# Gathering each chunk of edges once and copying it to the ring for every step that uses it

**Profiler page.** How to read it: one execution, slowest core, us unless ns; L and a number is a source line. 1 busy time by engine, 2 the same in 40 slices (tenths; PEclk the granted TensorE clock), 3 DMA queues, 4 the chain that set the end, 5 groups by cost and what they waited for, 6 DMA issues and landing times.

```text
span 6470.6 us, 170540 instructions
## 1 busy us (share of the span) xinstructions
PE 4658.5 (72%) x33358; PEld 3972.0 (61%) x33359; DVE 4967.9 (77%) x14638; ACT 4069.0 (63%) x10772; POOL 4216.8 (65%) x4619
## 2 busy tenths in 40 slices
PE   7766666697666666976666679766666797666676
PEld 6656555576655665766665567665555676655663
DVE  6677777776777777777777777777777778777777
ACT  3466666645666666456666654666666547666665
POOL 1577777526777775277777743777777347777774
PEclk9888888898888888988888889888888898788877
DMA  6433333353333333533333335333333353333332
GB/s 219 145 108 106 107 107 107 89 237 108 107 107 107 107 106 99 235 100 107 107 107 107 108 119 216 101 107 107 107 107 107 140 195 102 106 106 107 106 107 61
DMA packets 305707, 782.53 MB, mean 121 GB/s; under 512 B 105615, under 2 KB 138740, under 8 KB 304532
## 3 DMA queue, kind: packets, MB, share of 16 engines
q0 software_dynamic: 196080, 535.69, 28.4%
q1 hardware_dynamic: 109092, 241.62, 9.9%
HBM read 572.56 MB, written 195.88 MB: 119 GB/s over the span
## 4 chain that ended last, share of the span: by engine, by line
PE 29%; DVEq 22%; issue 18%; DVE 17%; POOL 7%; DMA 4%; ACT 2%; ACTq 1%; POOLq 0%; SPq 0%
DVEq L1475 7%; POOL rows L567 7%; DVEq L1465 6%; PE ps L705 5%; PE ps L867 4%; PE ps L900 4%; DMA rows<-table,idx_now 3%; PE ps L905 3%; PE ps L729 3%; DVEq L287 3%; PE ps L716 3%; PE ps L699 2%; DVE prod L1459 2%; DVE oh L1352 2%; DVE wmsg L1436 1%
## 5 line engine op out<-in xcount | busy, mean ns | idle before, releaser
L567 POOL DMA_INDIRECT rows<-table,idx_now x4085 | 3958.6, 969 | 1383.4 <-issue 1140.2
L1017 ACT ACTIVATE prod<-iota_n,dloc 128x128 bf16<-128x128 f32 x6240 | 1983.4, 389 | 21.0 <-issue 1.8
L899 PE MATMUL ps<-zeros,identb 128*128 128x132 bf16 x2080 | 517.6, 249 | 1441.2 <-DVE wmsg L1436 1207.9
L867 PE MATMUL ps<-qn,ohT 128*128 x8320 | 1446.1, 328 | 81.3 <-issue 62.8
L867 PEld LDWEIGHTS ps<-qn,ohT 128*128 128x128 f32 x8320 | 1266.7, 232 | 161.5 <-issue 143.4
L899 PEld LDWEIGHTS ps<-zeros,identb 128*128 128x128 bf16 x2080 | 226.6, 109 | 1615.1 <-issue 1478.9
L1022 ACT ACTIVATE ohf<-prod,ones 128x512 f32<-128x512 bf16 x1040 | 750.6, 722 | 717.2 <-PE ps L905 630.1
L900 PE MATMUL ps<-wmsg,ohf 128*128 128x132 f32 x4160 | 1122.4, 358 | 0.0
L905 PE MATMUL ps<-wmsg,ohf 128*128 128x132 f32 x4160 | 979.2, 324 | 0.0
L1432 DVE TENSOR_TENSOR wmsg<-rows,weight 128x512 f32<-128x512 f32 x980 | 680.1, 694 | 332.9 <-issue 308.0
L1459 DVE TENSOR_TENSOR prod<-ps,rows 128x512 f32<-128x512 f32 x1040 | 715.1, 688 | 259.1 <-DMA rows<-table,idx_now 126.2
(11 more groups left out here) (169 smaller groups left out, 5582.5 us busy)
## 6 DMA issues: line engine op xcount, KB each, us to landing
table<-rows SPq DMA_DIRECT2D x245, 768.0 KB, 3.3
stage<-table SPq DMA_DIRECT2D x8320, 1.0 KB
rows<-table,idx_now POOLq DMA_INDIRECT x4085
rows<-in_node_type SPq DMA_DIRECT2D x5, 2613.0 KB, 10.6
rows<-stage SPq DMA_DIRECT2D x65, 128.0 KB
rows<-in_node_type SPq DMA_DIRECT2D x5, 512.0 KB, 4.4
out<-h SPq DMA_DIRECT2D x3, 704.0 KB
idx_row<-row_of SPq DMA_DIRECT2D x65, 0.5 KB
```

Source lines behind the costliest of these rows:

```text
L567: pool.indirect_dma_start(out=rows[:, slot, j, :], out_offset=None, in_=table, in_offset=bass.IndirectOffsetOnAxis(ap=idx_now[:, half, c:c ...
L867: last = pe.matmul(ps[:, 2 + b, j * P:(j + 1) * P], ohT[:, b, j, :], qn[:, at(ts[j]), :].rearrange("p a c -> p (a c)"), start=True, stop=True)
L899: pe.matmul(bank[:, AW:2 * AW], identb[:], zeros[:], start=True, stop=True)
L1017: act.activation(squares[:, turn % 2, j * P:(j + 1) * P], iota_n[:], ACT.Square, bias=dloc[:, at(4 * q + j)], scale=-1.0)
```

**Starting point.**

| what | value |
| --- | --- |
| median of the timed runs | 6477.25 us (6472.73 to 6480.11) |
| span of the profiled execution | 6470.6 us |
| PE busy | 4658.5 us (72%) |
| DVE busy | 4967.9 us (77%) |
| ACT busy | 4069.0 us (63%) |
| POOL busy | 4216.8 us (65%) |
| DMA queue of GpSimd (software) | 196080 packets, 535.69 MB, 28.4% of the 16 engines |
| DMA queue of the sync engine | 109092 packets, 241.62 MB, 9.9% |
| chain that ended last | PE 29%, DVEq 22%, issue 18%, DVE 17%, POOL 7%, DMA 4% |

**Reference program.**

```python
k = typed_linear(x, ntype, Wk).reshape(n, H, HD)      # H = 4 heads of HD = 32
q = typed_linear(x, ntype, Wq).reshape(n, H, HD)
v = typed_linear(x, ntype, Wv).reshape(n, H, HD)
kw = typed_linear_heads(k[src], etype, att)
a = jnp.sum(kw * q[dst], axis=-1) * pri[:, etype].T / np.sqrt(HD)
amax = jax.ops.segment_max(a, dst, num_segments=n)
ae = jnp.exp(a - amax[dst])
w = ae / jax.ops.segment_sum(ae, dst, num_segments=n)[dst]
m = typed_linear_heads(v[src], etype, msg) * w[:, :, None]
h = jax.ops.segment_sum(m, dst, num_segments=n).reshape(n, D)
return typed_linear(h, ntype, Wa) * alpha + x * (1 - alpha)
```

**Patch.** GpSimd gathers each of the 782 chunks of a layer once, into the twelve places of a new tile `chunk`, in an unrolled loop; place k modulo 12 is free again when the copies of the last step that used it have landed (`s_step`, waited for against a value loaded from `copied_by`). After each gather is issued it waits for the landing of the gather two before and counts it in `s_landed`. The sync queue loads, for each quad, the places and the needed landings of its four steps into registers, waits for the ring's place and the landings, and issues for each step a copy of 128 x 1 KB from `chunk` to the ring; after each issue it waits for the landing of the copy two before and counts it in `s_step`. VectorE waits for `s_step` alone. The gathers by the sync queue row by row, `stage`, and the double buffer of indices `idx_now` are gone. The four tables in `plan` are computed once, ahead of the layers. To make room, `seg_cap` and `lane_cap` (bf16) become signs in int8, multiplied by BIG where a softmax uses them.

```diff
-            def gather_rows(l, turn):
-
-                hold(sp, s_irow, l * (TURNS * 16) + turn * 16 + 16)
-                for g in range(GROUPS):
...
-            def to_ring(l, turn):
...
+            def in_ring(l, q, j):
+
+                sp.wait_ge(s_copy[j], (l * (QUADS if j < LAST_STEPS else QUADS - 1) + q + 1) * 16)
+                sp.sem_inc(s_step, 1)
 
             def edges_(l):
...
+                def body(q, slot, use, n):
+                    if beyond(q):
+                        return
+                    _, places = nc.values_load_multi_w_load_instructions(
+                        place_of[:, at(4 * q, 4)], engines=[mybir.EngineType.SP], min_val=0,
+                        max_val=(PLACES - 1) * ROW,
+                        skip_runtime_bounds_check_because="a step's place is its chunk modulo the places")
+                    _, needed = nc.values_load_multi_w_load_instructions(
+                        landed_by[:, at(4 * q, 4)], engines=[mybir.EngineType.SP], min_val=1, max_val=SP_,
+                        skip_runtime_bounds_check_because="a step's chunk counts from 0")
+                    if not is_first(q, RING):
+
+                        hold(sp, s_wm, l * QUADS + q - (RING - 1))
+                    if isinstance(q, int) and q == FREE_SLOTS:
+
+                        hold(sp, s_qn, l * TILES + TILES)
+                    for j in range(LAST_STEPS if is_last(q, QUADS) else 4):
+                        hold(sp, s_landed, l * CHUNKS + needed[j])
+                        sp.dma_start(rows[:, slot, j, :], chunk[:, at(places[j], ROW)]).then_inc(s_copy[j], 16)
+                        if j >= 2:
+                            in_ring(l, q, j - 2)
+                        elif not is_first(q):
+                            in_ring(l, q - 1, j + 2)
+                positions(sp, body)
+                for j in range(LAST_STEPS):
+                    in_ring(l, QUADS - 1, j)
...
+            def landed(l, k):
+
+                uses = -(-(CHUNKS - k % PLACES) // PLACES)
+                pool.wait_ge(s_gath[k % PLACES], (l * uses + k // PLACES + 1) * 16)
+                pool.sem_inc(s_landed, 1)
+
             def edges_(l):
-                def body(q, slot, use, n):
-                    if beyond(q):
-                        return
-                    if not is_first(q, RING):
-
-                        hold(pool, s_wm, l * QUADS + q - (RING - 1))
-                    half = slot // BQ
...
-                    for j in (range(1, STEPS - 4 * (QUADS - 1)) if is_last(q, QUADS) else
-                              range(1, 4) if slot == RING - 1 else range(4)):
-                        c = 4 * (slot % BQ) + j
-                        pool.indirect_dma_start(
-                            out=rows[:, slot, j, :], out_offset=None, in_=table,
-                            in_offset=bass.IndirectOffsetOnAxis(ap=idx_now[:, half, c:c + 1], axis=0)
-                        ).then_inc(s_gath[slot], 16)
-                positions(pool, body)
+                for k in range(CHUNKS):
+                    if k >= PLACES:
+                        if k % 4 == 0:
+                            _, freed = nc.values_load_multi_w_load_instructions(
+                                copied_by[:, k - PLACES:min(k - PLACES + 4, CHUNKS)],
+                                engines=[mybir.EngineType.Pool], min_val=1, max_val=STEPS,
+                                skip_runtime_bounds_check_because="the steps of the chunks up to one are 1 to STEPS")
+                        hold(pool, s_step, l * STEPS + freed[k % 4])
+                    place = (k % PLACES) * ROW
+                    pool.indirect_dma_start(
+                        out=chunk[:, place:place + ROW], out_offset=None, in_=table,
+                        in_offset=bass.IndirectOffsetOnAxis(ap=idx[:, k:k + 1], axis=0)
+                    ).then_inc(s_gath[k % PLACES], 16)
+                    if k >= 2:
+                        landed(l, k - 2)
+                landed(l, CHUNKS - 2)
+                landed(l, CHUNKS - 1)
...
@@ -1365,11 +1380,12 @@
-                        dve.tensor_copy(seg_now[:], seg_cap[:, at(n), :].rearrange("p a c -> p (a c)"))
+                        dve.tensor_scalar(seg_now[:], seg_sign[:, at(n), :].rearrange("p a c -> p (a c)"), BIG, None,
+                                          ALU.mult)
...
@@ -1454,12 +1464,7 @@
                         dve.wait_ge(s_qe, l * QUADS + q + 1)
-                        if slot < RING - 1:
-                            dve.wait_ge(s_gath[slot], (l * (QUADS // RING) + use) * 64 + 64)
-                        else:
-                            landed = 16 * (STEPS - 4 * (QUADS - 1) - 1) if is_last(q, QUADS) else 48
-                            dve.wait_ge(s_gath[slot], l * LAST_PLACE + use * 48 + landed)
-                            dve.wait_ge(s_side, (l * (QUADS // RING) + use) * 16 + 16)
+                        dve.wait_ge(s_step, l * STEPS + (STEPS if is_last(q, QUADS) else 4 * q + 4))
```

More of the change, by code:

```diff
@@ L30 @@
 I32 = mybir.dt.int32
-U8 = mybir.dt.uint8
+I8 = mybir.dt.int8
+U16 = mybir.dt.uint16
 ALU = mybir.AluOpType
@@ L45 @@
 SP_ = 4 * QUADS
-LAST_PLACE = 48 * (QUADS // 16 - 1) + 16 * (STEPS - 4 * (QUADS - 1) - 1)
-GROUPS = 8
-GROUP = P // GROUPS
+LAST_STEPS = STEPS - 4 * (QUADS - 1)
+PLACES = 12
 BS, BQ = 32, 8
 BLOCKS = QUADS // BQ
-TURNS = BLOCKS // 2
 assert BLOCKS * BQ == QUADS and BS * H == P and BS == 4 * BQ
@@ L69, in gnn @@
     table = nc.dram_tensor("table", (TILES * P * ET, ROW), F32, kind="Internal").ap()
-    table_bytes = table.rearrange("(o n) c -> o (n c)", o=1).bitcast(U8)
     table_tiles = table.rearrange("(t p e) c -> t p (e c)", p=P, e=ET)
@@ L90, in gnn @@
         pick = sb("pick", [P, 2, 4])
-        idx = sb("idx", [P, SP_], I32)
+        idx = sb("idx", [P, CHUNKS], I32)
         dloc = sb("dloc", [P, SP_])
[L94 to L98, removed]
+        plan = sb("plan", [P, SP_], U16)
+        tile_of = plan[0:1, :]
+        place_of = plan[32:33, :]
+        copied_by = plan[64:65, 0:CHUNKS]
+        landed_by = plan[96:97, :]
+        seg_sign = sb("seg_sign", [P, BLOCKS, P + 1], I8)
+        lane_sign = sb("lane_sign", [P, BLOCKS, P], I8)
         join = sb("join", [H, SP_ + 1], BF16)
@@ L131, in gnn @@
         wmsg = sb("wmsg", [P, 2, 4, AW])
-        stage = sb("stage", [P, ROW])
-        idx_row = sb("idx_row", [1, P], I32)
+        chunk = sb("chunk", [P, PLACES * ROW])
         score = sb("score", [P, 2, P])
@@ L212, in gnn @@
         s_h = sem("h_updated")
[L213 to L217, removed]
+        s_gath = [sem(f"gathered{i}") for i in range(PLACES)]
+        s_landed = sem("chunks_landed_in_order")
+        s_copy = [sem(f"step_copied{j}") for j in range(4)]
+        s_step = sem("steps_in_ring_in_order")
         s_oh = [sem(f"onehot_ready{i}") for i in range(2)]
@@ L287, in tiles_of @@
             _, ts = nc.values_load_multi_w_load_instructions(
-                tile_of[0:1, at(4 * q, 4)], engines=[engine], min_val=0, max_val=TILES - 1,
+                tile_of[:, at(4 * q, 4)], engines=[engine], min_val=0, max_val=TILES - 1,
                 skip_runtime_bounds_check_because="a step's tile counts the tiles 1..TILES-1 that began before it")
@@ L354, in gnn @@
         step_chunk = flat[:, 13312 + SP_:13312 + 2 * SP_]
+        begun = flat[:, 13312 + 2 * SP_:13312 + 3 * SP_]
         def prep_arrays():
-            return ((dst_f.rearrange("p (k c) -> p k c", k=CB), 0),
-                    (idx_f.rearrange("p (k c) -> p k c", k=CB), 1))
+            return (dst_f.rearrange("p (k c) -> p k c", k=CB), idx_f.rearrange("p (k c) -> p k c", k=CB))
         def steps_of(kb):
@@ L431, in types_load @@
                              ).then_inc(s_types2, 16)
-            def index_row(turn):
-                sp.dma_start(idx_row[:], row_of[:, at(turn)]).then_inc(s_irow, 16)
-            def gather_rows(l, turn):
-                hold(sp, s_irow, l * (TURNS * 16) + turn * 16 + 16)
-                for g in range(GROUPS):
[L441 to L448, removed]
@@ L450, in to_ring @@
-            def to_ring(l, turn):
[L452 to L459, removed]
-            def edges_(l):
[L462 to L470, removed]
+            def in_ring(l, q, j):
+                sp.wait_ge(s_copy[j], (l * (QUADS if j < LAST_STEPS else QUADS - 1) + q + 1) * 16)
+                sp.sem_inc(s_step, 1)
@@ L547, in _ @@
             pool.drain().then_inc(s_pool0, 1)
-            pool.memset(seg_cap[:], -BIG)
+            pool.memset(seg_sign[:], -1)
             pool.drain().then_inc(s_pool0, 1)
+            def landed(l, k):
+                uses = -(-(CHUNKS - k % PLACES) // PLACES)
+                pool.wait_ge(s_gath[k % PLACES], (l * uses + k // PLACES + 1) * 16)
+                pool.sem_inc(s_landed, 1)
             def edges_(l):
-                def body(q, slot, use, n):
-                    if beyond(q):
-                        return
-                    if not is_first(q, RING):
```

(71 more changed lines are left out.)

**Forecast.** GpSimd's gathers were taken to bound the edge stage narrowly; dropping below the other engines' 77.8 us a turn gains 115 us, less 25 us for the longer way and DMA traffic: 6477 - 90 = 6387 us, range 6280 to 6620.

**Outcome.** The kernel now needs 26.5% more time.

The changed kernel takes 8191.59 us (median, 8188.69 to 8201.53) against 6478.26 us: 1.265 times the time before, 95% interval 1.264 to 1.267. It is 1713 us slower.

A forecast was written before the change was run, and what follows sets the result against it.

The forecast's parts named there:

- GpSimd sets the pace before, with 1.25 us a gather, and the other engines have 77.8 us a turn: Edge stage: GpSimd narrowly the slowest, 63 gathers or 78.6 us a turn, falling to 75.1 us, below the others' 77.8 us.
- 115 us of forecast gain: Edge stage: 2.1 us saved in about eleven of thirteen turns over five layers, before 25 us is taken off.
- A quad needs two register loads of 0.345 us on the sync queue: Sync queue: two loads of 0.345 us and four copies of 0.50 us issue make 2.7 us a quad.
- The rest of the stream fits: 4.5 us a quad in all: Sync queue: with register and semaphore work and landing waits, 4.5 us a quad, against the 4.86 us VectorE needs.
- the in-order count two copies behind: Sync queue: it waits for a copy's landing, about 2.5 us, with only two more copies behind it.
- The added waits and register loads on GpSimd hide behind a running gather: GpSimd, edge stage: the additions cost nothing visible, as the one wait per quad does, so gathers stay at 1.25 us.
- The slower case: copies at 5.2 us a quad, 6690 us: Sync queue: copies and in-order waits take 5.2 us a quad, 0.2 us more over 1040 quads, near 6690 us; slower 0.33.

**Why the prediction was wrong.**

The prediction was 6387 us, a gain; measured were 8191.59 us. The main cause is that the sync queue, through which every step now goes, became the slowest path: 6.49 us a quad of four copies, where the kernel before needed 4.86 to 4.99 us. The largest part of the loss is one thing that the change did beside its idea: its tables are unsigned 16-bit, and a load of such values into registers takes 0.20 us a value. With the tables in 32 bits, and nothing else changed but a mask on two waits, the kernel took 7371 us, 820 of the 1713 us less. These 820 us are from the loads of all four queues that read the tables; the share of the sync queue's loads alone was not separated. Most of the rest, 640 us, came back when GpSimd no longer had to wait for a landing only two gathers behind.

**GpSimd sets the pace before, with 1.25 us a gather, and the other engines have 77.8 us a turn.** Only partly borne out. The gathers did stay at 0.97 us, and there are 4% fewer. The 1.25 us left out part of the idle time: all 1383.4 us before 4085 gathers make it 1.31 us. And in the kernel before GpSimd too waited for a free place in the ring, that is for VectorE's weighing (us, times, longest):

```profile
POOL rows L567 <- DVE wmsg L1436: 140.9, 440, 7.1
```

VectorE waited 126.2 us, 112 times, for rows, so each of the two held the other back. And with 32-bit tables and all three loosenings (loads for four quads, copies counted four behind, GpSimd's landings three behind), when VectorE waited only 65.7 us for rows instead of 126.2, the kernel still took 6533.59 us, 0.7% more than before. The 115 us of forecast gain never showed; what set the pace there was not separated.

**A quad needs two register loads of 0.345 us on the sync queue.** This step failed, as the price was taken from VectorE's load of a 32-bit table. Measured were 1.306 and 1.017 us, 2.32 us instead of 0.69 us. The profile before had a nearer row that was not used, the sync queue's own load of sixteen 32-bit values at 1.23 us, and the change itself turns the 32-bit table of tiles into an unsigned 16-bit one, in a line that the diff above leaves out. The type is the cause, not the queue, the partition or the traffic: in 32 bits, in the same partitions and beside the same copies, the loads took 0.541 and 0.462 us; and in the kernel before, with only the table of tiles made 16-bit, VectorE's loads went from 0.344 to 0.948 us and the time from 6475.61 to 6866.20 us.

The Trainium skill, Runtime: NRT & Kernel Launch, Instruction fetch mechanics, puts a `TENSOR_LOAD` of registers, which that page describes as a load from HBM, at about 200 ns a register. The 16-bit loads from on-chip memory come to the same, 0.20 us a value; the 32-bit ones do not, at 0.056 us a value (0.462 us for four, 1.137 us for sixteen on the sync queue). An estimate by that page's price, for the eight values of a quad, is 1.6 us.

**The rest of the stream fits: 4.5 us a quad in all.** This missed as well. Four issues of 0.486 us are 1.94 us of the 6.49, the loads 2.32, and register and semaphore work with the landing waits the other 2.2 us. Only 0.27 us of that is waiting for copies to land (280.1 us in all), so the in-order count two copies behind, which the prediction named, was the smaller part: with four copies behind instead of two the changed kernel took 7879 us (one run), 313 us less.

**The added waits and register loads on GpSimd hide behind a running gather.** This failed too, hidden below the first cause. After each issue GpSimd waits for the landing of the gather two before. With 32-bit tables, loads for four quads and copies counted four behind, this wait held the kernel at 7174 us, a gather with its idle time at 1.54 us; waiting for the gather three before instead brought 6534 us and 1.37 us, 640 us less, and nothing else was changed. With the sync queue's waits and increments also thinned out to one a quad, and GpSimd's wait left as it was, the kernel took 7290 us and the sync queue idled 2045 us for GpSimd. The trace of that run shows the sum: a gather landed 3.2 us after its start (median; one in the chain of waits of the kernel before took 2.71 us), and a gather that had stood over 0.4 us started 1.05 us after the landing that it waited for, or 1.4 us after it where it was the one in four with the register load in between (medians). From these an estimate is 3.2 + 1.05 us for three gathers, 1.4 us each, and 0.1 us more for the load: 1.5 us a gather instead of 1.25.

**The slower case: copies at 5.2 us a quad, 6690 us.** Half right: a serial stream on the sync queue was the mechanism, but copies and in-order waits took 2.2 us of a quad (four issues 1.94 us, waits 0.27 us), less than the register loads with 2.3 us, and the whole was 6.49 us. The range ended at 6620 us, below its own slow case.

So the order is: 16-bit tables first, 820 us when undone alone; then the sync queue's shorter stream (loads for four quads and copies counted four behind), 197 us, and GpSimd's wait for landings three behind instead of two, 640 us, in that order of undoing. The parts belong to that order; loosening GpSimd's wait alone in the changed kernel was not tried. Between 6533.59 us and 6487.54 us, before on that chip, 46 us stay. By the traces all of them lie in the edge stages: from VectorE's first product with gathered rows to its last, the five layers add up to 4996 us before and 5049 us here. Their cause stays open. The copies' DMA traffic, 768.72 MB on the sync queue, is in that 6533.59 us, so it can't account for more.

The granted TensorE clock fell from 0.843 to 0.729, and the expand matmuls went from 328 to 370 ns each. That goes with the waiting: in the run at 6534 us the clock was 0.827 and the same matmul took 332 ns. No run shows it as a cause of its own.

**What to carry to other kernels.**

Before a per-step stream is moved to a queue, add up that queue's own instructions for one period, loads, waits, increments and issues, from rows of the same queue and the same data type; busy tables do not show them. Tables that are loaded into registers are better kept in 32 bits here, even where 16 bits save on-chip memory. A wait for a landing n behind holds a gather to at least (landing time + time from the landing to the next start) / (n + 1), as the estimate above does for n = 2; work it out for each such wait before it is called hidden.

**What the runs showed of the hardware.**

A register load of unsigned 16-bit values took 0.22 us and 0.20 us a value on the sync queue (the second of two loads: 1.017, 1.817, 3.417 us for four, eight, sixteen). In 32 bits the same load took 0.24 us and 0.056 us a value (0.462 and 1.137 us for four and sixteen). Four 16-bit values took 0.95 to 1.15 us on VectorE, TensorE and GpSimd as well, and four 32-bit ones 0.32 to 0.35 us. The Trainium skill, DMA: Bandwidth & Descriptors, Latency and other measured facts, gives a floor of about 600 ns for a `tensor_load`. The 32-bit loads of four values here, at medians of 0.32 to 0.54 us, are below it on all four queues, so the measurement decides.
